# Attention over 40 fields: v without its block of zeros, attend on four array tiles

### What is the reference?

```python
B, F, E = x.shape          # 2048, 40, 64
H, D = 4, 32
q = (einsum('bfe,oe->bfo', x, Wq) + bq).reshape(B, F, H, D)   # k and v likewise
att = einsum('bfhd,bghd->bhfg', q, k) / sqrt(64)
att = softmax(att, axis=-1)
out = einsum('bhfg,bghd->bfhd', att, v).reshape(B, F, H * D)
y = relu(out + einsum('bfe,oe->bfo', x, Wr) + br)             # all in float32
```

### What does the change do?

v is kept as it comes out of PSUM, with side 0 in partitions 0 to 39 and side 1 in partitions 64 to 103, so ScalarE copies it in one instruction of all partitions, where it had four of 64. The block of zeros goes, and with it the clearing of `v_bd` at the start. The scores are laid out in the same way by side. Attend multiplies each sample and head by itself, 40 partitions by 33 columns; for pairs 2 and 3 (j = 1) it writes to the other half of the partitions. The division takes one reciprocal for both banks and three multiplications: one for j = 0, and two of 64 partitions for j = 1, which put the halves back. Attend signals once, at its end, where it did so for each j.

```diff
             def values_and_residual(n):          # ScalarE
                 act.wait_ge(vr_made, n + 1)
...
-                    act.wait_ge(o_made, 2 * (n - VB + 1))
-                for side in range(SIDES):
-                    for m in range(MEMBERS):
-
-                        nc.scalar.copy(v_bd[HALF * m:HALF * (m + 1), n % VB, side::SIDES, :, m, 0:DIM],
-                                       vr_bank[HALF * side:HALF * (side + 1), m::MEMBERS, 0:OUT].rearrange("k j (h d) -> k j h d", d=DIM)).then_inc(v_ready, 1)
+                    act.wait_ge(o_made, n - VB + 1)
+                nc.scalar.copy(v[:, n % VB, :, :, 0:DIM],
+                               vr_bank[:, :, 0:OUT].rearrange("k i (h d) -> k i h d", d=DIM)).then_inc(v_ready, 1)
...
             def normalise(n):                    # VectorE
-                for j in range(2):
-                    dve.wait_ge(o_made, 2 * n + j + 1)
-                    nc.vector.reciprocal(r_sum[:, j], o_part[:, j, :, DIM]).then_inc(sums_ready, 1)
...
-                    nc.vector.tensor_tensor(y_att[:, n % 2, half(j)].rearrange("r (a d) -> r a d", d=DIM),
-                                            o_part[:, j, :, 0:DIM], r_sum[:, j].unsqueeze(2).to_broadcast([P, 8, DIM]),
+                dve.wait_ge(o_made, n + 1)
+                nc.vector.reciprocal(r_sum[:], o_part[:, :, :, DIM]).then_inc(sums_ready, 1)
...
+                for of, to, j in ((slice(0, P), slice(0, P), 0), (slice(0, HALF), slice(HALF, P), 1), (slice(HALF, P), slice(0, HALF), 1)):
+                    rows = of.stop - of.start
+                    nc.vector.tensor_tensor(y_att[to, n % 2, half(j)].rearrange("r (a d) -> r a d", d=DIM),
+                                            o_part[of, j, :, 0:DIM], r_sum[of, j].unsqueeze(2).to_broadcast([rows, 8, DIM]),
                                             ALU.mult).then_inc(att_ready, 1)
...
             def attend(n):                       # TensorE
-                for j in range(STACKS // SIDES):
...
-                    for h in range(HEADS):
                         for side in range(SIDES):
-                            at = FIELDS * (STACKS * (h // 2) + SIDES * j + side)
-
-                            mm = nc.tensor.matmul(o_bank[HALF * side:HALF * side + FIELDS, j, 0:8 * VW].rearrange("f (m h v) -> f m h v", m=MEMBERS, h=HEADS)[:, :, h],
-                                                  pT[:, n % 2, h % 2, at:at + FIELDS],
-                                                  v_bd[:, n % VB, SIDES * j + side, h],
-                                                  start=True, stop=True, skip_group_check=True)
-                    mm.then_inc(o_made, 1)
+                for a in range(2 * HEADS):
+                    h = a % HEADS
+                    for j in range(2):
+                        i = 2 * j + a // HEADS
+                        at = FIELDS * (PAIRS * (h // 2) + i)
+                        for side in range(SIDES):
+                            rows = slice(HALF * side, HALF * side + FIELDS)
+
+                            to = HALF * (side ^ j)
+                            mm = nc.tensor.matmul(o_bank[to:to + FIELDS, j, VW * a:VW * (a + 1)], pT[rows, n % 2, h % 2, at:at + FIELDS],
+                                                  v[rows, n % VB, i, h], start=True, stop=True, skip_group_check=True)
+                mm.then_inc(o_made, 1)
...
-            for buf in range(VB):                # GpSimd, at the start
-
-                pool.memset(v_bd[:, buf].rearrange("k a h m v -> k (a h m v)"), 0.0).then_inc(v_cleared, 1)
+            pool.memset(v[:].rearrange("k b i h v -> k (b i) h v")[:, :, DIM:VW], 1.0).then_inc(ones_set, 1)
```

### What does the profiler show before the change?

The page is one execution under the profiler, slowest core; times in us unless marked ns, Lnnn a source line. Parts: engine busy times, 40 slices in busy tenths (PEclk is TensorE's granted clock), DMA queues, the critical chain, the costliest instruction groups (busy, mean ns, idle before and its releaser), DMA issues.

```text
span 156.7 us, 8536 instructions; the slowest of 8 cores (153.7 to 156.7 us)
## 1 busy us (share of the span) xinstructions
PE 139.4 (89%) x3531; PEld 115.9 (74%) x3531; DVE 112.5 (72%) x368; ACT 132.1 (84%) x363; POOL 117.1 (75%) x119
## 2 busy tenths in 40 slices
PE   7489739999999999999999999999999999997850
PEld 2187629888888888888888888888788888885740
DVE  4776616777777777777877777777777778776762
ACT  3438842899999999999999999999989999998681
POOL 7774642688888888888887888888877888856760
PEclk9968996999999999999999999999999999999999
DMA  1899940001110111110111111111111111111123
GB/s 63 221 286 332 350 198 9 6 6 42 48 46 25 66 45 48 41 48 30 36 34 42 46 46 46 48 46 44 46 46 46 40 39 35 33 42 46 48 90 121
DMA packets 4471, 11.48 MB, mean 73 GB/s; under 512 B 912, under 2 KB 1168, under 8 KB 4176
## 3 DMA queue, kind: packets, MB, share of 16 engines
q1 hardware_dynamic: 4432, 10.93, 21.2%
HBM read 5.69 MB, written 5.24 MB: 70 GB/s over the span
## 4 chain that ended last, share of the span: by engine, by line
PE 79%; issue 6%; DVE 4%; POOL 3%; DMA 2%; ACT 2%; POOLq 1%; SPq 0%; DVEq 0%
PE vr_bank L456 21%; PE o_bank L544 20%; PE s_buf L500 19%; PE o_bank L456 11%; PE s_buf L523 8%; DMA w_raw<-w_in 2%; POOL m_diag L214 2%; POOL y_sum L223 1%; DVE y_att L424 1%; POOLq L58 1%; ACT v_bd L273 1%; DVE w_high L368 1%; DVE s_buf L398 1%; DVE y_sum L432 1%; DVE w_first L372 0%
## 5 line engine op out<-in xcount | busy, mean ns | idle before, releaser
L214 POOL TENSOR_TENSOR m_diag<-m_split,ident 128x640 bf16<-128x640 bf16 x32 | 43.9, 1373 | 28.6 <-DVE m_split L413 28.6
L273 ACT COPY v_bd<-vr_bank 64x256 f32<-64x256 f32 x128 | 47.7, 372 | 3.6 <-PE vr_bank L456 1.2
L398 DVE TRANSPOSE_TENSOR_REDUCE s_buf<-s_buf 128x20 f32<-128x640 f32 x32 | 27.7, 865 | 20.6 <-PE s_buf L500 20.6
L223 POOL TENSOR_TENSOR y_sum<-res,y_att 128x512 f32<-128x512 f32 x31 | 39.6, 1279 | 2.6 <-DVE y_att L424 0.5
L500 PE MATMUL s_buf<-qT,kT 32*40 32x40 f32 x2048 | 33.4, 206 | 6.3 <-issue 2.5
L544 PE MATMUL o_bank<-v_bd,pT 128*40 128x66 f32 x1024 | 37.5, 226 | 1.6 <-ACT pT L297 0.8
L500 PEld LDWEIGHTS s_buf<-qT,kT 32*40 32x40 f32 x2048 | 25.7, 116 | 16.6 <-issue 8.5
L456 PE MATMUL vr_bank<-w_first,x_high 128*128 128x256 f32 x128 | 35.3, 307 | 0.9 <-ACT res L278 0.9
L544 PEld LDWEIGHTS o_bank<-v_bd,pT 128*40 128x40 f32 x1024 | 32.1, 119 | 4.0 <-issue 1.5
L456 PE MATMUL vr_bank<-w_second,x_low 128*128 128x256 f32 x128 | 32.6, 287 | 0.0
L424 DVE TENSOR_TENSOR y_att<-o_bank,r_sum 128x256 f32<-128x256 f32 x64 | 27.2, 425 | 4.3
(11 more groups left out here) (43 smaller groups left out, 120.0 us busy)
## 6 DMA issues: line engine op xcount, KB each, us to landing
y<-y_rows SPq DMA_DIRECT2D x64, 80.0 KB
x_raw<-xT_in SPq DMA_DIRECT2D x1, 2560.0 KB, 20.3
x_raw<-xT_in SPq DMA_DIRECT2D x1, 1280.0 KB, 12.3
x_raw<-xT_in SPq DMA_DIRECT2D x1, 640.0 KB, 7.8
x_raw<-xT_in SPq DMA_DIRECT2D x2, 160.0 KB, 4.5
x_raw<-xT_in SPq DMA_DIRECT2D x1, 320.0 KB, 6.7
w_raw<-w_in SPq DMA_DIRECT2D x1, 256.0 KB, 3.9
bias_raw<-bias_in SPq DMA_DIRECT2D x1, 160.0 KB, 3.0
```

Of the source, the lines that this page charges most:

```text
L214: pool.tensor_tensor(m_diag[:], m_split[:, n % 2].unsqueeze(2).to_broadcast([P, BLOCKS, QUAD]), ident[:].unsqueeze(1).to_broadcast([P, BLO ...
L223: pool.tensor_tensor(y_sum[:, n % 3], res[:, n % RB], y_att[:, n % 2], ALU.add).then_inc(sum_ready, 1)
L273: nc.scalar.copy(v_bd[HALF * m:HALF * (m + 1), n % VB, side::SIDES, :, m, 0:DIM], vr_bank[HALF * side:HALF * (side + 1), m::MEMBERS, 0:OUT ...
L398: nc.vector.tensor_reduce(m_part[n % 2].rearrange("k (t b) -> k t b", t=2), s_buf[n % 2][:, :, 0:TOK].rearrange("k t (b c) -> k t b c", c= ...
```

### How long did it take before?

| what | value |
|---|---|
| time, median of 3 runs | 159.17 us (156.25 to 159.25) |
| profiled execution | 158.51 us, span of its slowest core 156.7 us |
| one steady step (start of attend at 91.29, the next at 95.46) | 4.17 us |
| busy, share of the span: TensorE (PE) | 89% |
| ScalarE (ACT) | 84% |
| GpSimd (POOL) | 75% |
| VectorE (DVE) | 72% |
| chain that ended last: vr_bank L456, o_bank L544, s_buf L500 | 21%, 20%, 19% |

### What did the forecast say?

VectorE's loop was taken to bound the step at 3.95 us, not 4.17: 0.22 us less in 28 steps, or 6 us; the start saves 1, the end loses 0.5. So 6.5 us under 159.17: 152.6 us, range 149 to 157.5.

### Faster or slower?

Change in run time: +20.1%.

The changed kernel takes 188.85 us (188.36 to 191.42, 4 runs) against 158.54 us of the kernel before (156.25 to 159.25, 4 runs). The ratio is 1.201, with an interval of 1.184 to 1.218: 20% slower. The chance given to "slower by over 2%" was 0.13.

The account below looks back on a forecast made before the run.

Parts of the forecast that it names:

- the rate of attend: In attend on TensorE: 64 records load at the scores' rate of 32 weights in 0.40 us, a gain of 0.16 us.
- TensorE sets the pace, ScalarE is nearly as full: Steady part before: TensorE's step takes 4.17 us; one copy of v at 0.59 us frees ScalarE of about 0.95 us.
- Attend takes 0.8 to 1.0 us, I take 0.9: Attend on TensorE, with twice the multiplications, each half as wide, falls from 1.06 us to 0.9 us a step.
- VectorE's loop comes to 3.95 us a step: Attend 0.9, reciprocal 0.35, three multiplications 0.68, then 1.96 to the end of the keys' copy, and 0.06: 3.95 us.
- The start saves 1 us, the end loses 0.5: Outside the steady steps: copies of v on the start's chain save 1 us; end halves no longer overlapping lose 0.5 us.
- The strongest way to the other side: Attend at 1.0 us or more and VectorE's loop at 4.3 us: 162 us; slower by over 2% had chance 0.13.

### Why was the prediction wrong?

The main cause of the 20% is that TensorE runs out of instructions. The change cuts attend into twice as many multiplications, each half as wide. A float32 multiplication is two multiplication records, each with a weight load, so with both kinds counted a step went from 220 records to 284, and 256 of them pass in the 2 us of scores and attend. The instructions come in blocks of 16 KB, 250 such records apart, and at the stalls TensorE could use a block only 2.3 to 3.1 us after its transfer began, 1.3 to 1.6 us after it landed. In the changed kernel those transfers began 106 to 221 records ahead of the need. Where these records fall in the dense stretch they pass in 1 to 2 us, and TensorE stands still: 13 times, 16.7 us in all. Some of the stalls come with the lower of its two clock levels, in that step or the next, and beside a good step that is longer by 0.13 us (3.6 us in all) what is left of the loss in the steady part, 8.6 us, lies in such steps. The number that shows the cause: the kernel before, with nothing changed but attend's multiplications cut in two by columns, went from 158.1 to 172.2 us, with stalls at borders of the same blocks; of its 14 us some 4.5 are a longer attend. And the other way round, with v and the exponentials in bfloat16, which makes attend 64 records again and leaves all else of the change, the kernel took 162.7 us and not 188.9.

The step of the prediction that failed is the rate of attend. It took the rate of the scores, 32 weight loads in 0.40 us, for attend's 64 too, and put the wait for instructions at nothing, without a reason. The runs showed 16.7 us of such waits in its place.

A second cause is in the figure too: VectorE's third multiplication. With the changed kernel's division in two multiplications of 128 partitions, and the exchange of halves left out, it took 176.5 us and not 188.9. With both that and bfloat16 it took 151.2 us against 158.1, close to the 152.6 that were predicted, but by other terms: a good step of 3.60 us where 3.95 was expected, and eight stalls where none was.

On this the Trainium skill, page "Runtime: NRT & Kernel Launch", section "Instruction fetch mechanics", says that instructions are refilled in 16 KiB blocks of 256; the trace agrees (36 transfers, 0.59 MB, and stalls whole multiples of 250 weight loads and multiplications apart, waits not counted). The same section holds that the fetch is hidden by the rate at which instructions are issued. This case's trace differs, and decides: 256 records passed in about 2 us here, and a block took up to 3.1 us from the start of its transfer to its first instruction.

Point by point:

- "TensorE sets the pace, ScalarE is nearly as full": right for the kernel before. One copy of v took 0.595 us (predicted 0.59), and ScalarE fell from 84% to 53% busy.
- "Attend takes 0.8 to 1.0 us, I take 0.9": 0.75 us in a good step, counted as the 1.06 us before were, so a little faster than the range. It is this very speed that brings the stalls. In the scores the rate held for 128 records at a time; now it had to hold for 256, and where a block border fell in the second half of them or just behind, it did not 13 of 16 times.
- "VectorE's loop comes to 3.95 us a step": mis-sized, and the way back was another one. The third and second multiplication were counted at 0.34 us spacing, as between neighbours of 128 partitions. The two of 64 partitions that exchange the halves start 0.45 us after their predecessor, so three take 1.33 us and two of 128 partitions 0.76. And the loop that closes first goes by the projection of the keys, which needs the last part of the division: 0.56 us of projection, 1.11 of scores, 0.88 of the maximum, 0.37 of the reciprocal and 1.38 from the first multiplication to the next projection, 4.30 us in all. The 1.96 us that were counted from the last multiplication to the end of the copy of keys were mostly TensorE's own work (values, residual and projections), which did not wait for the division. With two multiplications and bfloat16 the good step fell to 3.60 us.
- "The start saves 1 us, the end loses 0.5": 3.4 us less and 4.2 more. The start of the traced core before held a stall of the same kind, of 2.5 us, that ended 1.38 us after a block had landed; it fell away, so most of this saving is luck and not the copies of v. The end has a low clock (0.60 from 170 us on) and the longer division.
- The strongest way to the other side was named as VectorE's loop at 4.3 us, with 162 us. That is almost exactly the good step of 4.30 us, and what the kernel takes with bfloat16 (162.7). It was the right rival for what the loop costs, some 12 of the 38 us between the changed kernel and the one without the third multiplication and with bfloat16. Its other half, that attend would issue no faster than 1.0 us, did not come. The stalls weren't among the rivals.

What stays open: why a transfer begins no sooner, and what the 1.3 to 1.6 us after the landing are; no run varied either. That the stalls bring the clock down is not shown: it fell in steps with stalls and in those right behind them, but stalls of 1.6 and 1.8 us left it full, and in the kernel before with tiny multiplications added, in attend or spread out, it was low for long stretches without a stall. How the 25 us divide between standing and the lower clock is worked out from one core's trace (16.7 and 8.6 us) and was not separated by a run. The bfloat16 kernel also makes attend itself shorter, 0.38 us in place of 0.81. In its good steps that changed little, since the loop through VectorE sets them (4.16 us against 4.30), but the run alone doesn't exclude a part of it in the 26 us; that more records alone bring the stalls is shown by the kernel before with attend cut in two.

### What carries over to other kernels?

Count TensorE's instructions before cutting multiplications for more tiles, and count them by stretch: in this chip's traces each block of 16 KB (250 weight loads and multiplications) needed 2.3 to 3.1 us from the start of its transfer, and the transfer did not begin before the border ahead was passed. So a stretch with 256 of them in 2 us stalled where a border fell in its second half or just behind it (13 of 16 times), and one with 192 in 1.5 us stalled in eight places. The kernel before, with 192 in 2.1 us, was already near that edge. The sign of such a stall is a wait by "issue" in the middle of a uniform group, at records whole multiples of a constant number apart, with a transfer of the instruction queue that ends about 1.4 us before TensorE goes on. A type that makes one record of two gave most of the time back here, and the wider multiplications of the kernel before hardly stalled.

When three short operations replace two on an engine off the chain, follow their last signal to who waits for it, here the next projection into the same bank.

### What was not expected of the hardware?

- A stall can cost more than its length: a step with a stall of 2.0 us took 7.37 us and not 4.30, with a clock of 0.77 in it. But it need not: a step with a gap of 1.77 us took 5.96 us at a clock of 1.00. In the kernel before with attend cut in two by columns, gaps up to 1.6 us left the clock at 1.00 in all steady steps but one.
- VectorE's multiplications of 128x256 follow each other at 0.34 us, so the next starts before the 0.42 us of the one before are over. Those of 64 partitions that write to the other half take as long, 0.42 us, and start 0.03 us after the one before has ended, 0.45 us apart.
- Tiny bfloat16 multiplications of 32 rows between those of 128 rows cost 0.30 us for each pair of them (0.37 us a group in place of 0.07), with one column of work each.
